# Attention on VectorE: the next group's score maximum and subtraction right behind the reciprocal, the older group's normalised rows behind them

**Trace summary.** One profiled execution on the slowest core, in us unless ns is written; L12 is line 12 of the kernel. 1 busy time (PEld: TensorE's weight loads), 2 busy tenths in 40 slices (PEclk: granted clock), 3 DMA queues, 4 the chain that ended last, 5 costly groups with the idle time before them and its releaser, 6 DMA issues.

```text
span 272.3 us, 4922 instructions
## 1 busy us (share of the span) xinstructions
PE 242.8 (89%) x1992; PEld 205.9 (76%) x1992; DVE 186.6 (69%) x467; ACT 62.5 (23%) x116; POOL 54.7 (20%) x71
## 2 busy tenths in 40 slices
PE   0997975788868999899999899899979999999996
PEld 0996645677633588889889899888868888888763
DVE  1838297778886259999999999799968767511100
ACT  3701136353453241313122734100000000000000
POOL 5014055124322523315042520000000000000000
PEclk9999999999965899999999999999999999999999
DMA  7970000211003261161124520200000000000000
GB/s 250 387 241 0 0 1 2 103 60 32 18 19 94 63 216 39 31 202 41 41 79 153 159 76 0 92 0 2 0 19 2 0 22 0 0 22 0 19 2 12
DMA packets 14806, 17.01 MB, mean 62 GB/s; under 512 B 848, under 2 KB 12992, under 8 KB 14784
## 3 DMA queue, kind: packets, MB, share of 16 engines
q1 hardware_dynamic: 13776, 15.70, 17.6%
q10 hardware_dynamic: 1008, 1.00, 1.0%
HBM read 15.48 MB, written 1.21 MB: 61 GB/s over the span
## 4 chain that ended last, share of the span: by engine, by line
PE 54%; DVE 36%; ACT 4%; issue 3%; ACTq 1%; DVEq 0%; POOL 0%
PE ps L1091 23%; PE ps L1054 9%; PE ps L1113 5%; PE ps L846 4%; DVE topi L719 3%; PE ps L995 3%; DVE big L818 3%; DVE top L716 3%; PE ps L1088 3%; DVE big L570 2%; DVE xn L530 2%; PE ps L921 2%; PE ps L962 2%; PE ps L871 2%; DVE stats L522 1%
## 5 line engine op out<-in xcount | busy, mean ns | idle before, releaser
L1091 PE MATMUL ps<-ue,big 128*128 128x256 f32 (+1 forms) x320 | 72.3, 381 | 1.4 <-DVE big L818 1.4
L1091 PEld LDWEIGHTS ps<-ue,big 128*128 128x128 f32 (+1 forms) x320 | 57.2, 182 | 12.1 <-DVE big L818 1.8
L1054 PE MATMUL ps<-hn_hi,de_hi 128*128 128x296 f32 x128 | 40.7, 318 | 2.1 <-ACT big L497 1.1
L818 DVE TENSOR_TENSOR big<-ps,big 128x1024 f32<-128x1024 f32 (+1 forms) x19 | 22.7, 1197 | 26.9 <-PE ps L1113 26.2
L1054 PE MATMUL ps<-hn_lo,de_hi 128*128 128x296 f32 x128 | 38.3, 300 | 0.0
L1054 PE MATMUL ps<-hn_hi,de_lo 128*128 128x296 f32 x128 | 38.2, 298 | 0.0
L497 ACT ACTIVATE big<-ps 128x592 f32<-128x592 f32 x32 | 21.1, 665 | 44.5 <-PE ps L1054 44.4
L1054 PEld LDWEIGHTS ps<-hn_hi,de_hi 128*128 128x128 f32 x128 | 24.1, 188 | 4.5 <-DVE actT L765 1.9
L1054 PEld LDWEIGHTS ps<-hn_lo,de_hi 128*128 128x128 f32 x128 | 24.1, 188 | 1.2 <-issue 1.2
L1054 PEld LDWEIGHTS ps<-hn_hi,de_lo 128*128 128x128 f32 x128 | 24.1, 188 | 0.0
L704 DVE TENSOR_TENSOR late<-eqx,wsel 128x2048 f16<-128x2048 f16 (+1 forms) x19 | 22.7, 1197 | 0.7
(11 more groups left out here) (127 smaller groups left out, 386.4 us busy)
## 6 DMA issues: line engine op xcount, KB each, us to landing
de<-in_down_t SPq DMA_DIRECT2D x16, 256.0 KB, 2.9
ue<-in_up_e SPq DMA_DIRECT2D x4, 1024.0 KB, 6.9
big<-in_patches SPq DMA_DIRECT2D x6, 296.0 KB, 5.6
big<-in_w_tok ACTq DMA_DIRECT2D x6, 128.0 KB, 5.7
big<-in_w_qkv SPq DMA_DIRECT2D x1, 768.0 KB, 9.0
h_scratch<-big SPq DMA_DIRECT2D x5, 111.0 KB
late<-in_keys_bd SPq DMA_DIRECT2D x1, 512.0 KB, 9.9
downT<-in_wdown_t SPq DMA_DIRECT2D x1, 512.0 KB, 9.2
```

Of the source, the lines that this page charges most:

```text
L818: chain(nc.vector.tensor_tensor(dst, pv, dst, ALU.mult), g_ready)
L1054: last = mm(ps[:, 2 + 2 * (e % 2) + a, 0:HALF], half[:, (e // 2) % SPLITS, k, own], src[:, k, a * HALF:(a + 1) * HALF], start=(n == 0), st ...
L1091: last = mm(acc, sil[:, e, j * 128:j * 128 + Q * v], ue[:, e, :], start=False, stop=(e == EX - 1))
```

**Starting point.**

| | us |
|---|---|
| median of 3 runs | 273.88 |
| lowest, highest | 272.88, 273.96 |
| the profiled execution | 274.31 |
| its span, first to last instruction | 272.3 |

**Task.**

```
h = token_embedding(x) + pos_emb                   # 16 x 37 rows of 256
h = h + attention(layernorm(h)) @ w_o              # 16 heads of 16, causal, rotary
n = layernorm(h)
h = h + mlp(n) + experts(n)                        # experts: top-8 of 128 + 128 keys, 4096 experts
```

```
scores = einsum('bhqd,bhkd->bhqk', q, k) * 16 ** -0.5 + bias
attn   = softmax(scores, axis=-1)
```

**Modification.** In VectorE's loop the call of `hidden_norm(gi - 2)` moves behind `softmax_front(gi + 1)`. No instruction is added, removed or altered, and the order on the other four engines stays as it is.

```diff
             for gi in range(1, NG):
                 softmax_back(gi)
+                if gi + 1 < NG:
+                    softmax_front(gi + 1)
                 if gi >= 2:
                     hidden_norm(gi - 2)
-                if gi + 1 < NG:
-                    softmax_front(gi + 1)
-                else:
+                if gi + 1 == NG:
                     gated_rest(0)
                     gated_rest(1)
                 hidden(gi - 1)
```

**Estimate beforehand.** Bound: end of attention, first on VectorE (5.49 us period, line 530 stretched by GpSimd), then TensorE at low clock. Queries end 5.57 us earlier, less 0.5, gain 5.1: 274.31 to 269.2 profiled, 268.8 median; range 267.8 to 272.0.

**After the run.** The edit saved 1.1% of the run time.

| | before | after |
|---|---|---|
| median, us (8 runs each) | 273.89 | 270.46 |
| lowest, highest | 272.88, 274.55 | 269.71, 272.19 |
| the profiled execution | 274.31 | 269.71 |
| its span | 272.3 | 267.8 |
| VectorE, busy us | 186.6 | 183.6 |

The changed kernel takes 0.9886 of the time before, 95% interval 0.986 to 0.9912: 3.4 us less as a median. That is inside the range on record (267.8 to 272.0) and 1.7 us above the forecast. The ratios in this document are formed from executions within 1.5% of the fastest one of the same kernel, so that they differ a little from the quotients of the medians, which hold all of them.

What follows compares the result with a forecast made beforehand.

Steps and rivals of the forecast that it cites:

- the forecast: End of attention: clock holds, queries end 5.57 us earlier, less 0.5; gain 5.1, median 268.8 us; chance 0.55.
- The collision: VectorE's line 530, rounds 2 to 4: GpSimd's multiplication stretches it to 1.29 us; moved away, it takes 0.41.
- Rival B: Line 530 stays at 1.29 us for another cause, VectorE's period stays 5.49: 273.9, no change; chance 0.09.
- The walk through the rounds: VectorE's attention rounds: additions 0.53, 0.97 and 1.86 us earlier after rounds 2, 3 and 4; hidden_T(4) 2.55 earlier.
- TensorE's turn ahead of it: TensorE before attend(4): with 32 fewer score products of 1.78/48 us each, 5.05 - 1.1 = 3.95 us.
- Rival D: VectorE's earlier rounds go unused because TensorE's order holds all back; gain 0.97 us, 272.9; chance 0.04.
- The clock: TensorE, end of attention: granted clock stays 1.00 from 78 to 94, queries take 3.68 us instead of 6.41.
- the long idle time in front of the fall is gone: TensorE before attend(4): idle time shrinks from 2.21 us to about 0.65; shorter later gaps remain.
- rival A: TensorE's clock falls anyway, a little later; gain 1.6 to 3.9, likeliest 2.55 us, so 271.3; chance 0.25.
- The term for the queries: Expert queries on TensorE if the clock falls: between some 5.1 and 7.36 us instead of 6.41, by when it returns.
- The cost that comes back: Last part of line 676 may wait on GpSimd's weight split: nothing to about 1.2 us, taken as 0.5.
- Rival C: Clock falls and queries end without restoring it; later queries and first expert products run at half clock: 275.8; chance 0.05.

Runs made afterwards that it cites:

- The filler: Changed kernel plus six 128x256 fp32 TensorE products nobody reads, in idle times at the end of attention: 268.76 us, ratio 0.981; again beside others 269.16 us.
- round 4 alone: Changed kernel with the new order only in round 4, old in rounds 2 and 3, plus unread TensorE products: 269.81 us; second try, five products, 270.06 us.
- the late splits alone: Changed kernel with round 5's two weight splits (line 648) moved behind the addition and statistics of group 4: 267.5 us, ratio 0.979.

**Why the prediction came out as it did.**

**The collision, right.** Line 530 takes 0.41 us in rounds 2 to 4 and 1.26 in round 5. Without the long multiplication it is short in the old place as well. Rival B, where it stays long, falls.

**The walk through the rounds, right to 0.2 us.** From the mark:

| | predicted | measured |
|---|---|---|
| addition of group 1 | 4.95 | 4.97 |
| addition of group 2 | 10.00 | 10.02 |
| last subtraction | 13.19 | 13.22 |
| addition of group 3 | 14.58 | 14.64 |
| `attend` of group 4 | 15.57 | 15.71 |
| addition of group 4 | 19.93 | 19.99 |
| scaled rows of group 4 | 22.09 | 22.15 |
| `hidden_T(4)` | 22.54 | 22.71 |

`attend` of group 4 comes 0.14 us late because TensorE's turn ahead of it, from one `probs_T` to the next, took 4.09 us (68.03 to 72.12) where 3.95 had been worked out. The sum itself had a slip: 32 score products of 1.78/48 us are 1.19 and not 1.1, so that it should have given 3.86, and 0.23 us of the turn are in no term of it.

In rounds 2 and 3 the maximum waits for TensorE's scores (0.50 and 0.58 us idle), in round 4 it does not, as the walk has it. Rival D, with 0.97 us, falls: 1.81 at a held clock.

**The clock, wrong.** The step that failed is "the long idle time in front of the fall is gone", with the conclusion that the clock then holds. It fell in all eight executions of the changed kernel by their mean clock of 0.981 to 0.987, and in the profiled one in front of the last projection, with no idle time above 1.03 us anywhere near. I had read one idle time of 2.21 us as the cause because it stood right in front of the fall. What came about is rival A. The filler shows that the fall depends on how much TensorE does in this stretch, since it held the clock in all twelve executions of the changed kernel. It does not show how much is enough: with round 4 alone, five products held it in one of six.

The measured 270.46 us lies in the range because the range took in rival A. It is not a confirmation of the forecast of 268.8, whose condition failed.

**Rival A's size.** Its 2.55 us were right in kind: `hidden_T(4)` came 2.31 us earlier behind the mark. The term for the queries, "between some 5.1 and 7.36", was taken at 6.41 as before. It measured 5.22, at the good end, and adds 1.2. Together they are the 3.5 us by which the profiled executions differ, counted from the mark, and, within the spread, the 3.4 of the medians, where A had 2.55 as its likeliest.

**The cost that comes back, too large.** The term of 0.5 us for line 676 beside a weight split measured nothing. The last part of that line took 0.79 us in the kernel before, 0.49 in the changed one and 0.32 with filler, and from the end of the queries to the first expert product passed 1.83 or 1.84 us in all three. Only with round 4 alone and filler, where it took 0.96, did any of it come through: 0.14 us.

**Rival C** did not occur in the profiled execution: the clock was back at 85.4, before the queries ended. One of the eight executions (272.19 us) has a mean clock of 0.981 and not 0.987. By these means the low stretch was some 10 us long there and some 7 in the others, an estimate from the mean clock and the span. It was not profiled, and no run shows where in it the clock came back.

The forecast's gain at a held clock, 5.57 less 0.5, is to be set against 5.26, by which the new order with filler is shorter from the mark than the kernel before. The mechanism was right and its sums were, but for the 0.5, and the condition on which they were given was not met.

**What to carry to other kernels.**

A short instruction that takes three times its usual time next to another engine's work is worth moving even if nothing else moves, and what its new place saves is told by a walk that adds, at each step, whichever comes last: here two waits for scores took back some 0.9 of 2.7 us. Whether a low clock goes away must not be read from one idle time in front of its fall; a few products that nobody reads, in the idle times, show what the clock costs, and whether it is worth anything to keep them. Their effect has to be read from the granted clock each time, since one placing of them held it in twelve executions and another in one of six. Where executions differ ahead of the place that was changed, compare marks inside the profile and not the totals.

**What the runs showed of the hardware.**

**Executions differ ahead of the change.** The products of line 846, the first of the program, start 0.21 us apart at first and then 0.12. In the profiled execution of the changed kernel the spacing changes at 10.32 us, in that of the kernel before at 12.60, and in that of the new order with filler at 13.56. The mark follows it: 58.32, 59.28 and 59.80. The 25th product starts at 11.61 in the changed kernel and at 12.60 in the kernel before, which are the 0.96 us of the mark to 0.03. Over all the profiled executions the mark lies between 58.3 and 59.8 us, a little wider than the spread of the totals of the new order with filler (1.2 us). The granted clock is shown as 1.00 throughout, though a spacing that nearly halves is what its two levels (1.2 and 2.4 GHz) would make; that it is the clock is a reading and not shown. The Trainium skill (TensorE: Matmul & The Clock Gate, section What's actually happening) says that the monitor of this clock does not restart with the kernel. The trace agrees with that as far as a change of spacing that comes at another moment in each execution can.

**One tensor in SBUF is enough for a collision.** VectorE's line 530 reads one tensor, and beside GpSimd's multiplication it ends 0.14 us behind the end of it: 1.29 us for 0.41 with columns of scalars, 1.30 for 0.29 with immediates. The maximum (line 612) and the subtraction (line 614), which read PSUM, run beside the same multiplication in 0.77 us.

**The columns of scalars cost time.** The same instruction on 111 rows of 256 takes 0.41 us with a mean and a factor from SBUF, and 0.29 with immediates. The addition from PSUM on as many columns takes 0.42. So 0.41 us, which looked like the rate of that addition, did not rule out a faster way of reading under the columns; whether there is one with the columns too, no run shows. The Trainium skill (GPSIMD Engine Reference, section Key points) names VectorE's two-port mode among what contends with GpSimd. If the 0.29 us are that mode, the stretch was to be expected, and the reading of this page that I gave for rival B was wrong.

**The clock can fall without a long idle time:** in the changed kernel the idle times ahead of the fall were 0.64, 0.43, 0.29, 0.16 and 1.03 us. And it does not fall in each execution of one program: the late splits alone took 267.0 to 267.7 us in four executions with a mean clock of 1.0, and 270.8 and 271.5 in two with 0.986 and 0.98.
